# A graph network of four layers: registers loaded by four, gathers without a loop, segment maxima in two steps, a second sum place, blocks turned on TensorE

**Trace summary.** The page is one execution under the profiler, slowest core; times in us unless marked ns, Lnnn a source line. Parts: engine busy times, 40 slices in busy tenths (PEclk is TensorE's granted clock), DMA queues, the critical chain, the costliest instruction groups (busy, mean ns, idle before and its releaser), DMA issues. The chain is left out here.

```text
span 4216.3 us, 77285 instructions
## 1 busy us (share of the span) xinstructions
PE 3373.9 (80%) x15062; PEld 2137.3 (51%) x15063; DVE 3101.6 (74%) x6431; ACT 1710.1 (41%) x4220; POOL 1859.1 (44%) x1890
## 2 busy tenths in 40 slices
PE   3999998688888972887888878688888878769797
PEld 2555554344444451755555555465555545449744
DVE  4777776776666637299999999739999999862366
ACT  0677776366666632333333332133333333223201
POOL 1777775377666500255555553025555555300000
PEclk8999999899999996899889898698888898869999
DMA  1444444244444401355444443044444444300294
GB/s 50 154 152 155 158 157 141 72 154 150 143 143 143 138 26 39 113 140 136 128 134 132 126 137 89 18 130 135 132 129 131 131 132 129 87 25 18 58 286 106
DMA packets 244750, 501.57 MB, mean 119 GB/s; under 512 B 113793, under 2 KB 140630, under 8 KB 244502
## 3 DMA queue, kind: packets, MB, share of 16 engines
q0 software_dynamic: 106496, 330.67, 28.8%
q1 hardware_dynamic: 134496, 165.40, 11.6%
q10 hardware_dynamic: 3510, 3.20, 0.2%
HBM read 368.55 MB, written 110.11 MB: 114 GB/s over the span
## 5 line engine op out<-in xcount | busy, mean ns | idle before, releaser
L1322 POOL DMA_INDIRECT rows<-dram_kv,index x832 | 913.4, 1098 | 319.1 <-issue 234.4
L627 PE MATMUL bank<-src_onehot_a,dst_onehot_a 128*128 128x512 fp8e4 (+1 forms) x3640 | 840.8, 362 | 0.0
L1381 PE MATMUL bank<-rows,edge_node 128*128 128x264 f32 x1664 | 631.9, 467 | 129.0 <-DVE acc L1548 128.2
L639 PE MATMUL bank<-rows,onehot_a 128*128 128x257 f32 (+1 forms) x1664 | 542.6, 408 | 153.6 <-DVE acc L733 127.4
L733 DVE TENSOR_TENSOR acc<-bank,acc 128x257 f32 (+1 forms) x832 | 352.7, 424 | 424.5 <-PE bank L639 384.4
L1345 PE MATMUL bank<-queries,node_edge 128*128 x1664 | 613.1, 456 | 48.5 <-DVE s L1466 12.2
L603 POOL DMA_INDIRECT rows<-in_x,index x416 | 450.6, 1083 | 159.4 <-issue 116.2
L627 PEld LDWEIGHTS bank<-src_onehot_a,dst_onehot_a 128*128 128x128 bf16 x3640 | 348.2, 99 | 339.5 <-issue 21.2
L603 POOL DMA_INDIRECT rows<-dram_x,index x416 | 432.3, 1039 | 159.2 <-issue 116.5
L639 PEld LDWEIGHTS bank<-rows,onehot_a 128*128 128x128 f32 x1664 | 289.6, 193 | 342.7 <-DVE acc L733 242.6
L1345 PEld LDWEIGHTS bank<-queries,node_edge 128*128 128x128 f32 x1664 | 315.7, 218 | 242.9 <-issue 218.4
(11 more groups left out here) (254 smaller groups left out, 4591.2 us busy)
## 6 DMA issues: line engine op xcount, KB each, us to landing
dram_edge_counts<-row_counts SPq DMA_DIRECT2D x104, 800.0 KB
rows<-dram_edge_counts SPq DMA_DIRECT2D x25, 800.0 KB, 4.7
rows<-dram_kv,index POOLq DMA_INDIRECT x832
dram_kv<-kv_out SPq DMA_DIRECT2D x50, 260.0 KB, 2.0
rows<-in_x,index POOLq DMA_INDIRECT x416
rows<-dram_x,index POOLq DMA_INDIRECT x416
dram_x<-x SPq DMA_DIRECT2D x50, 128.0 KB, 1.7
fresh<-dram_segment_bias SPq DMA_DIRECT2D x104, 32.0 KB
```

Of the source, the lines that this page charges most:

```text
L627: mm = pe.matmul(counts(c), dst_onehot[:, ring, n, :], src_onehot[:, ring, n, :].bitcast(F8)[:, edges(c)], start=c in ON_DVE and n == 0, s ...
L639: pe.matmul(part, onehot[:, j // HG, j % HG, :], t.rows[:, slot, j, 0:cols], start=True, stop=True, skip_group_check=True).then_inc(part_d ...
L1322: pool.indirect_dma_start(t.rows[:, slot, j, :], None, d.kv, bass.IndirectOffsetOnAxis(t.index[:, slot, j:j + 1], 0)).then_inc(gathered[sl ...
L1381: pe.matmul(t.ps[3 + j % 2][:, 0:W], onehot[:, slot, j, :], t.rows[:, slot, j, 0:W], start=True, stop=True).then_inc(part_done, 1)
```

**Old kernel.**

- time, median of 3 runs: 4210.05 us (4208.7 to 4215.41)
- profiled execution, time: 4218.31 us
- its span: 4216.3 us
- mean granted TensorE clock: 0.901 of full speed
- busy: TensorE, VectorE, ScalarE, GpSimd: 80%, 74%, 41%, 44% of the span
- 105 to 727 us (first `aggregate`): TensorE, VectorE, GpSimd busy: 569.51, 442.48, 451.31 us
- 1740 to 2410 us (in the first `attend`): 531.72, 596.15, 358.96 us
- 3992 to 4143 us (`neighbour_sums`): 135.28, 87.31, 0.00 us

**Task.**

```
agg = segment_sum(x[src], dst); mean by count; relu(agg @ W.T + b)       # layer 0
mean = segment_sum(x[src], dst) / max(deg, 1); dense, norms, relu          # layer 1
for l in range(2):                                                         # layer 2
    e = sum(q[dst] * k[src], -1) / sqrt(32)            # 8 heads
    m = segment_max(e, dst); a = exp(e - m[dst]); z = segment_sum(a, dst)
    agg = segment_sum(v[src] * a / (z[dst] + 1e-9), dst); out = layer_norm(agg @ Wo + h)
mlp
src2 = concat([edges[:, 1], edges[:, 0]]); dst2 = concat([edges[:, 0], edges[:, 1]])
neighbor_sums = segment_sum(verts_w1[src2], dst2)                          # layer 3
```

**Modification.**

- `places` reads up to four places or bins with one load instruction into four registers; VectorE and TensorE had loaded one at a time.
- The gathers of `aggregate` and `attend` are written out without a loop, and take their indices from `src_idx` itself instead of from a copy.
- `aggregate` puts odd pairs' sums into a second place, in the bank of the short seventh count chunk; that chunk is counted before the sixth, and merged within its own batch.
- `attend` finds maxima in two steps: the first and last segments' maxima of each pair, a scan over the 16 of a batch there and back, then scans of 128 columns over 64 rows (pair and head). Masks for this are made once in `build_tables` and kept in DRAM.
- `neighbour_sums` loads the column blocks as they are; ScalarE makes them float, TensorE turns them in pieces of four, and VectorE adds each piece to the row block.

```diff
 aggregate
-        part = t.ps[0][:, 0:cols]
+        def part(j):
+            return t.ps[0][:, 0:cols] if j % 2 == 0 else t.ps[1 + SHARED][:, P:P + cols]
-            def step(i, slot):
-                pool.tensor_copy(t.index[:, slot, :], t.src_i[:, bass.ds(i * G, G)]).then_inc(index_copied, 1)
-                pool.wait_ge(index_copied, i + 1)
+            for i in range(NBATCH):
                 for j in range(G):
+                    k = i * G + j
                     pool.indirect_dma_start(t.rows[:, slot, j, 0:width], None, table,
-                                            bass.IndirectOffsetOnAxis(t.index[:, slot, j:j + 1], 0)
+                                            bass.IndirectOffsetOnAxis(t.src_i[:, k:k + 1], 0)
-                    if in_loop(i) or k >= 1:
-                        pe.wait_ge(added, k)
-                    pe.matmul(part, onehot[...], t.rows[...])
-                    if j < NC:
-                        count(i, slot, j)
+                    two_back(pe, added, k)
+                    if j == G - 1:
+                        pe.wait_ge(merged, (i + 1) * len(ON_DVE))
+                    pe.matmul(part(j), onehot[...], t.rows[...])
+                    if j < 5:
+                        count(i, slot, j)
+                    if j == G - 2:
+                        pe.wait_ge(added, k)
+                        count(i, slot, SHARED)
+                        count(i, slot, 5)
+def places(nc, engine, table, k, count, top):
+    return nc.values_load_multi_w_load_instructions(table[0:1, bass.ds(k, count)], engines=[engine],
+                                                    min_val=0, max_val=top)[1]
 attend, VectorE
-                dve.tensor_tensor_scan(run_max[:, par, 0:half], fresh[...], score_bank[0:H, :], start, ALU.add, ALU.max)
-                dve.tensor_tensor_scan(run_max[:, par, half:2 * half], ...)
-                dve.tensor_tensor_scan(seg_max[:, ::-1], fresh[:, par, 1:G * P + 1][:, ::-1], run_max[:, par, ::-1], ...)
+            def find_ends(b, par):
+                dve.tensor_tensor_reduce(unused, score_rows, first, 1.0, -BIG, ALU.add, ALU.max, ends[:, 0:1])
+                dve.tensor_tensor_reduce(unused_2, score_rows, last, 1.0, -BIG, ALU.add, ALU.max, ends[:, 1:2])
+                dve.tensor_tensor(laid_out[:, :, :], own(2), ends[...], ALU.mult)
+            def chain(b, par):
+                dve.tensor_tensor_scan(chain_max[:, par, :], links[:, par, 0:2 * G], end_rows, start, ALU.add, ALU.max)
+                dve.tensor_tensor_scan(full_max[:, ::-1], links[...], chain_max[:, par, ::-1], -BIG, ALU.add, ALU.max)
+            def scans(b, par):
+                dve.tensor_tensor(picked[:, :, :], own(2), limit_rows..., ALU.mult)
+                dve.tensor_reduce(limits[:, :], picked..., AX_X, ALU.add)
+                dve.tensor_tensor_scan(from_left[:, :], masks[:, par, 0:P], score_rows, limits[:, 0:1], ALU.add, ALU.max)
+                dve.tensor_tensor_scan(seg_max[:, ::-1], masks[...], from_left[:, ::-1], limits[:, 1:2], ALU.add, ALU.max)
 attend, TensorE: eight transposes of scores and eight of maxima a batch become one each, and between them
+                pe.matmul(end_rows, own_head[:, :], laid_out...)      # step 3 of the eight
+                pe.matmul(limit_rows, head_own..., full_max[:, :])    # step 4
 neighbour_sums
-                sp.dma_start_transpose(out_of[b % 2], d.edge_counts[0:NP, b * P:(b + 1) * P])
-                dve.tensor_tensor(both[b % 2], into[b % 2], out_of[b % 2], ALU.add)
+                sp.dma_start(out_of[b % 2], d.edge_counts[0:NP, b * P:(b + 1) * P].rearrange("(c p) n -> p c n", p=P))
+                    act.copy(columns_f[:, lo:hi, :], out_of[b % 2][:, lo:hi, :])
+            def turn_piece(b, c):
+                if b * NC + c >= 1:
+                    pe.wait_ge(piece_ready, b * NC + c)
+                for n in range(4 * c, min(4 * c + 4, NB)):
+                    mm = pe.transpose(turned_piece[:, (n % 4) * P:(n % 4 + 1) * P], columns_f[:, n, :], t.ident[:, :])
+                for c, (at, n) in enumerate(CHUNKS):
+                    dve.wait_ge(piece_turned, b * NC + c + 1)
+                    dve.tensor_tensor(both[b % 2][:, at:at + n], turned_piece[:, 0:n], into[b % 2][:, at:at + n], ALU.add)
+            for b in range(NB + 1):
+                for c in range(NC):
+                    if b < NB:
+                        turn_piece(b, c)
+                    if b >= 1:
+                        mm = sum_piece(b - 1, c)
```

More of the change, by code:

```diff
@@ L665, in keep_counts @@
                 n = ON_ACT.index(c)
-                act.wait_ge(chunk_done, i * NC + c + 1)
+                act.wait_ge(chunk_done, i * NC + IN_TURN.index(c) + 1)
                 if n == 0 and (in_loop(i) or i >= 2):
@@ L715, in merge @@
             def merge(i, slot, c):
-                dve.wait_ge(chunk_done, i * NC + c + 1)
+                dve.wait_ge(chunk_done, i * NC + IN_TURN.index(c) + 1)
                 if c == ON_DVE[0] and (in_loop(i) or i >= 2):
@@ L723, in merge, with add @@
                                          op0=ALU.mult, op1=ALU.add).then_inc(merged, 1)
-            def place(k):
-                return dve.value_load(t.acc_at[0:1, bass.ds(k, 1)], min_val=0, max_val=(NB - 1) * W)
-            def add(k, at):
+            def add(k, j, at):
                 dve.wait_ge(part_done, k + 1)
@@ L732, in add @@
                     dve.wait_ge(added, k)
-                dve.tensor_tensor(acc, part, acc, ALU.add).then_inc(added, 1)
+                dve.tensor_tensor(acc, part(j), acc, ALU.add).then_inc(added, 1)
             for n in range(TILES + 1):
@@ L751, in step @@
                         merge(i, slot, 3)
+                    if j == 7:
+                        merge(i, slot, SHARED)
             over_batches(dve, step, last=True)
-            add(K - 1, place(K - 1))
-            merge(NBATCH - 1, (NBATCH - 1) % SLOTS, 6)
+            at = places(nc, mybir.EngineType.DVE, t.acc_at, K - 2, 2, (NB - 1) * W)
+            add(K - 2, 0, at[0])
+            add(K - 1, 1, at[1])
         @block.sync
@@ L1236, in attend @@
         below = sb("below", [P, 2, G * H])
-        fresh = sb("fresh", [H, 2, G * P + 1])
-        run_max = sb("run_max", [H, 2, G * P])
-        seg_max = t.work[0:H, :, :].rearrange("p a b -> p (a b)")
+        GH = G * H
+        masks = sb("masks", [GH, 2, ROW])
+        links = sb("links", [H, 2, 2 * G + 1])
+        own_pair = sb("own_pair", [GH, G])
+        own_head = sb("own_head", [GH, H])
+        head_own = sb("head_own", [H, G, H])
+        ends = sb("ends", [GH, 2])
+        laid_out = sb("laid_out", [GH, G, 2])
+        chain_max = sb("chain_max", [H, 2, 2 * G])
+        full_max = sb("full_max", [H, 2 * G])
+        picked = sb("picked", [GH, G, 2])
+        limits = sb("limits", [GH, 2])
+        from_left = sb("from_left", [GH, P])
+        seg_max = t.work[0:GH, 0, 0:P]
+        unused = t.work[0:GH, 0, P:2 * P]
+        unused_2 = t.work[0:GH, 0, 2 * P:3 * P]
         first_max = sb("first_max", [1, H])
@@ L1257, in attend @@
         score_turned = sem("score_turned")
-        run_max_ready = sem("run_max_ready")
+        helpers_ready = sem("helpers_ready")
+        ends_found = sem("ends_found")
+        ends_waited = sem("ends_waited")
+        laid_out_ready = sem("laid_out_ready")
+        ends_turned = sem("ends_turned")
+        chain_ready = sem("chain_ready")
+        full_ready = sem("full_ready")
+        limits_turned = sem("limits_turned")
+        picked_ready = sem("picked_ready")
+        limits_ready = sem("limits_ready")
+        left_ready = sem("left_ready")
         seg_max_ready = sem("seg_max_ready")
@@ L1314, in _ @@
         def _(pool):
-            def step(i, slot):
-                if in_loop(i) or i >= SLOTS:
+            for i in range(NBATCH):
+                slot = i % SLOTS
+                if i >= SLOTS:
                     pool.wait_ge(part_done, (i - SLOTS + 1) * G)
-                pool.tensor_copy(t.index[:, slot, :], t.src_i[:, bass.ds(i * G, G)]).then_inc(index_copied, 1)
-                pool.wait_ge(index_copied, i + 1)
-                pool.sem_inc(index_taken, 1)
                 for j in range(G):
+                    k = i * G + j
                     pool.indirect_dma_start(t.rows[:, slot, j, :], None, d.kv,
-                                            bass.IndirectOffsetOnAxis(t.index[:, slot, j:j + 1], 0)
+                                            bass.IndirectOffsetOnAxis(t.src_i[:, k:k + 1], 0)
                                             ).then_inc(gathered[slot], 16)
-            over_batches(pool, step)
         @block.tensor
@@ L1346, in query, with turn_scores, turn_ends, turn_limits @@
                           start=True, stop=True).then_inc(query_done, 1)
[L1348 to L1355, removed]
+            def turn_scores(b, par):
+                pe.wait_ge(score_ready, (b + 1) * (G // 2))
+                if in_loop(b) or b >= 1:
```

(109 more changed lines are left out.)

125 lines of the change are left out of this document (71 added, 54 removed).

**Outcome.** Slower: a run takes 2.3% more time than it did.

The changed kernel takes 4311.09 us (median of 4 runs, 4310.47 to 4317.07), the kernel before 4212.73 us in the runs beside it. The ratio is 1.0234, with a 95% interval of 1.0218 to 1.0251: 98 us slower, where 4038 us was forecast. The stages run one after the other, so the difference can be taken apart by stage. In the table a sum stage and an attention go from their first to their last product on TensorE, the neighbour sums from the first load to the last product, the tables from the start of the span to the first sum product; the times are read from the two traces.

The account below looks back on a forecast made before the run. The prediction took GpSimd's gathers to bound the sum stages, VectorE attention, and a nearly full TensorE the neighbour sums. Its sum was 4210 - 80 - 190 + 90 + 8 = 4038 us, between 3900 and 4140.

Parts of the forecast that it names:

- Neighbour sums: Neighbour sums: 25 turns on TensorE and bank waits raise a block from about 5.6 to 9.3 us, 90 us more.
- Sum stages: Both sum stages: without the index copy and with less waiting on TensorE, 0.8 us less in each of 104 batches, 80 us.
- the gathers fill GpSimd: Sum stages: GpSimd idles only by issue or index copy; without the copy a batch falls from 11.98 to 11.1 us.
- The second sum place: Sum stages, TensorE: a sum no longer waits for the addition just before it; counted within the 80 us gain.
- Attention: Attention: VectorE sets the pace at 16.2 us a batch; cheaper scans save 1.8 us each, 190 us over 104 batches.
- took 0.3 off for waits: Attention: the five new small operations' own waits cost some 0.3 us of each batch's saving.
- the round trips to TensorE: Attention: the new round trips lie behind the multiplications and sums of the following step.
- Tables: Tables: they add about 8 us.
- The strongest way to the slower side: Whole kernel: slow piece loads and round trips together end at about 4250 us; chance of slower 0.08.
- slow 256-byte pieces: Neighbour sums, in the slower case: 256-byte pieces load slowly enough for 14 us per block, +210 us.
- costly round trips: Attention, in the slower case: the four round trips eat half of the gain, 95 us left.

**Why the prediction was wrong.**

The main cause of the measured outcome is the neighbour sums. Turning the blocks on TensorE instead of by the transposing load made that stage 267 us long instead of 155 us; with that part alone put back the changed kernel took 4202.5 us instead of 4311.1, a little under the kernel before. The second half of the answer is why nothing paid for it: 270 us of expected savings in the sum stages and the attentions came to some 25 us. Of the 273 us between the forecast of 4038 us and the result, 158 us lie in the attentions, 86 in the sum stages and 22 in the neighbour sums.

- Neighbour sums, forecast 90 us slower, measured 112 us. The mechanism was right: TensorE was already full there, four turns and an addition hold the one bank, and a piece of 512 columns takes 1.51 us in the timeline, as forecast. A block is 9.8 us instead of 9.3, since the short piece costs 0.77 us, and the first product comes 12 us later after the first load than before. ScalarE, which makes the columns float, is busy 69.4 of 230 us, and TensorE waited 1.6 us for it. The Trainium skill, in "VectorE: DVE Perf Modes", section "Rules for kernel authors", advises TensorE for turning 128 x 128 where PSUM will do, and the DMA crossbar otherwise. This case's traces show the other side: the load's turning was hidden beside TensorE's sums (155 us for the stage), and the turns on TensorE were not (267 us).

- Sum stages, forecast 80 us faster, measured 6 us slower. The step that failed is "the gathers fill GpSimd", taken to mean that GpSimd sets the batch. An engine that never waits for another can also be one that just keeps level, and the table of the kernel before had TensorE busy 570 of the first stage's 622 us, GpSimd 451. With the new gathers alone in the kernel before, the two stages became only 4 us shorter each, and GpSimd began to wait for TensorE, 38.9 us in 400. TensorE, nearly full, and VectorE taking turns on one bank set the batch; that they do is read from their waits for each other. The second sum place was to loosen that, and did so by less than 0.1 us in the first stage's median batch (11.89 to 11.82 us; in the second it rose to 12.16). The trace shows the additions coming late: a load of two places takes 1.18 us, ends 0.88 us after the merge before it, and the next product waits for the addition behind it. With all loads of places on VectorE left out, the first stage took 558 us instead of 617, with TensorE busy 543 us. The second took 556 us instead of 685, but there a stop at the end of each round of the loop went too (last section).

- Attention, forecast 190 us faster, measured 32 us. The sizes of the scans and small operations were about right: VectorE's busy time in the first attention fell from 806 to 686 us, 2.3 us a batch, where the forecast had 2.1 and took 0.3 off for waits. The step that failed is that this busy time was taken for the batch's time, with no price on the loads of four, which had no term in the sum at all: VectorE's idle time by issue, behind those loads, grew from 7.5 to 74.9 us in 600 us, where its busy time had fallen by 76 us. That the round trips to TensorE lie behind other work was right: without the loads, with all round trips, the attentions took 754 us (loads left out on VectorE) and 701 us (on TensorE too), and VectorE waited 15.2 us in 500 us ahead of the first operation that needs the second trip's answer.

- The loads of four. A place costs less in them, 1.54 us for four against four times 0.67. By the trace they lose because they come in one piece: in the attention a load begins as the operation before it begins, 0.67 us fits behind an operation of 0.69 us, and of 1.54 us some 0.8 us stay open. Put alone into the attention of the kernel before, on VectorE, they cost 205 us. Single loads in the changed order are no better (4315 us): there the trace has the short operations of the new maxima right ahead of them. That the loads are the cost is shown by leaving them out, with one thing beside them: the loop's program became shorter too, and 34 of the 101 us that the first attention gained on VectorE are a stop at the jump back that went with it. That another order would hide the loads was not tried. The Trainium skill, in "DMA: Bandwidth & Descriptors", section "Latency and other measured facts", gives about 600 ns as the floor of a tensor load, and says that the compiler unrolls by four by default to spread it. The trace shows less, 0.34 us for the load instruction itself, and that most of a load of four is the register work behind it.

- Tables, forecast 8 us slower, measured 3.5 us.

- The strongest way to the slower side was described as slow 256-byte pieces and costly round trips, at 4250 us. The kernel came out slower by neither: TensorE waited 1.6 us in 230 us for the loaded columns, a block took 9.8 us and not 14, and the gain of the attentions went to the loads, which were not in the sum.

**What to carry to other kernels.**

Before moving work onto an engine, look at what that engine does in that very stage: here a transposing load nearly kept pace with a full TensorE, which waited for its sums 16 of 130 us, and turns on TensorE in its place cost 112 us. Price register loads by their sequencer time against the length of the operation that runs ahead of each: here fewer and larger loads cost less in total and more on the path. An engine whose only idle time is its own issue is not shown to set the pace until the engines that it feeds are seen to wait for it; first compare the busy times in that stage.

**What the hardware showed beside this.**

Some loops stand still at the end of each round of four batches. In the changed kernel both sum stages run the same program but for one column, 310 instructions of VectorE a round. In the first, VectorE's sequencer goes on 0.24 us after the jump back, in the second 2.80 us (medians), and the second loses several us a round. The line of the instruction queue (packets, MB, share) in the first, 110 to 725 us, and in the second, 820 to 1490 us, and TensorE's waits in the second (total us, times, longest):

```profile
q14 instruction: 13, 0.11, 0.1%
```

```profile
q14 instruction: 61, 0.50, 0.2%
```

```profile
PE bank L663 <- DVE acc L758: 84.7, 94, 5.0
```

13 instruction packets against 61, and in each full round a wait of 5.0 us of TensorE for the addition that follows the jump back. Part of what a round loses is TensorE's clock: granted in full in the first stage (mean 1.00, 2.4 GHz), it was 0.72 in the mean of 12 us around one of these waits (1073 to 1085 us), so partly at 1.2 GHz, and 1.00 in the 12 us after that; for the same products TensorE was busy 568 us in the first stage and 593 us in the second. In the kernel before it was 10 against 59 packets, with stages of 621.8 and 674.1 us. The kernel with one load each had 62 packets in the first stage too, and that stage took 648.9 us. The attentions stand still as well, in the kernel before (2.8 us after a jump, 60 packets in 800 us) and in the changed one (3.4 us, 63 packets). Without loads on VectorE, 190 instructions a round in the sum stages and 275 in the attentions, no loop of these four stages did, and the second sum stage had 7 packets:

```profile
q14 instruction: 7, 0.06, 0.0%
```

There the two stages are equal, 558.0 and 555.8 us. So of the two sum stages the one with many instruction packets is the long one: the second is longer than the first by 52 us in the kernel before and by 67 us in the changed one. That the loops fetch their program again each round is read from these packets, not shown by a run of its own, and the length alone does not decide it: in the kernel before, the first sum stage ran 351 instructions a round without a stop; with one load each it ran 350, with a stop. The Trainium skill, in "Advanced Engine Details and Errata", section "ISA Cache", says that an engine's cache has only two lines of instructions, of 256 each; that fits loops which just do or do not stay resident, though no run here shows where in the lines a loop begins. What decides between the two stages of one kernel was not tried.
